# A decoder kernel: ten of 64 groups of gather weights multiplied on ScalarE, a reordered expert stage, and every returned tile scaled in place

## The edit

In the softmax stage ScalarE multiplies the last ten of the 64 groups of slot weights, one instruction for each group of 32 columns, and GpSimd the other 54. For the last two tiles GpSimd does the slot weights ahead of both folds. Behind the stage VectorE does the four clips ahead of the last tile's denominators, and then the statistics of the four blocks; TensorE transposes the four blocks and then does the four bias matmuls. Tile 0 of the combine is weighed, transposed and half copied ahead of the experts of block 3. In the combine all tiles are scaled in place in `EC` (before: the first three, the others into `slots`), its transposes use banks 2 to 5 and its results banks 6 and 7, and TensorE's program has every step written out instead of a loop. The loads for retention and for the last feed-forward wait for the transposes of the tiles whose place they take. TensorE's first step of retention stands ahead of its wait for the last copies. The change also drops a semaphore set beside the memset of a constant; the hunks for that are left out.

```diff
@@ -171,10 +171,7 @@
         bve, bnm, brs, bof = (sm[:, 32 + EC_N * i:32 + EC_N * (i + 1)] for i in range(4))
 
         NP = 5 * NE // 8
-
-        def in_place(t):
-
-            return isinstance(t, int) and t < 3
+        NA = 10
 
 
         off[0] = 0
@@ -371,15 +368,14 @@
 
             sp.wait_ge(c_np, (max(off_ret, off_attn) + E - 1) // E)
             sp.wait_ge(c_nv, (max(off_ret, off_attn) + E - 1) // E)
-            sp.wait_ge(c_tr, 4 * 3)
+            sp.wait_ge(c_tr, 4 * ((max(off_ret, off_attn) + E - 1) // E))
             sp.dma_start(decay, a["c_decay"]).then_inc(ld_ret, 16)
             sp.dma_start(wqkv, a["L1_attn_W_qkv"]).then_inc(ld_ret, 16)
             sp.dma_start(kvl, a["L1_attn_past_kv"].rearrange("h d e -> (h d) e")).then_inc(ld_ret, 16)
             sp.dma_start(gnw, a["L1_attn_gn_weight"].partition_broadcast(P)).then_inc(ld_ret, 16)
             sp.dma_start(gnb, a["L1_attn_gn_bias"].partition_broadcast(P)).then_inc(ld_ret, 16)
 
-            sp.wait_ge(c_np, NT)
-            sp.wait_ge(c_nv, NT)
+            sp.wait_ge(c_tr, 4 * NT)
             sp.dma_start(wf1, a["L1_ffn_W_fc"].rearrange("(c p) d -> p c d", p=P)).then_inc(ld_ffn, 16)
             sp.dma_start(wf2, a["L1_ffn_W_proj"]).then_inc(ld_ffn, 16)
             sp.dma_start(bfcr, a["L1_ffn_b_fc"].rearrange("(c p) -> p c", p=P), allow_slow_non_contiguous=True).then_inc(ld_ffn, 16)
@@ -498,8 +494,8 @@
             def slot_weights(t):
 
                 pool.wait_ge(e_rD, t + 1)
-                v = slots[:, t % 2, :].rearrange("p (n s) -> p n s", s=PS)
-                pool.tensor_tensor(v, v, bc(rD[:, t % 2, :].unsqueeze(2), PS), ALU.mult).then_inc(e_Dn, 1)
+                v = slots[:, t % 2, 0:(NE - NA) * PS].rearrange("p (n s) -> p n s", s=PS)
+                pool.tensor_tensor(v, v, bc(rD[:, t % 2, 0:NE - NA].unsqueeze(2), PS), ALU.mult).then_inc(e_Dn, 1)
 
             def shift_C(t):
 
@@ -521,11 +517,15 @@
             shift_C(0)
             at(xa0, NT)
             pool.wait_ge(x_ready, LN_MOE)
-            for t in range(1, NT + 1):
+            for t in range(1, NT - 1):
                 slot_weights(t - 1)
-                if t < NT:
-                    shift_C(t)
+                shift_C(t)
                 fold_C(t - 1)
+            slot_weights(NT - 2)
+            shift_C(NT - 1)
+            slot_weights(NT - 1)
+            fold_C(NT - 2)
+            fold_C(NT - 1)
 
 
             for b in range(4):
@@ -545,13 +545,8 @@
             def combine(j, par):
                 t = 2 * j + par
                 if ok(t + 2):
-                    if num(t) and t == 1:
-                        pool.wait_ge(y_mm, 4)
-                    if not (num(t) and t < 2):
-                        pool.wait_ge(c_tr, 4 * t + 4)
                     v = tile(EC, t + 2).rearrange("p (n s) -> p n s", s=PS)
-                    dst = v if in_place(t + 2) else slots[:, par, :].rearrange("p (n s) -> p n s", s=PS)
-                    pool.tensor_tensor(dst[:, 0:NP, :], v[:, 0:NP, :], mid(tile(rC, t + 2), NP), ALU.mult).then_inc(c_np, 1)
+                    pool.tensor_tensor(v[:, 0:NP, :], v[:, 0:NP, :], mid(tile(rC, t + 2), NP), ALU.mult).then_inc(c_np, 1)
                 if ok(t):
                     ln_rstd(LN_MOE + t, par, 1)
             steps(pool, combine, last=NT - 2)
@@ -865,6 +860,14 @@
                     act.wait_ge(e_log, 4 * t + b + 3)
                     act.copy(lgc[:, t % 2, E // 2 + 512 * b:E // 2 + 512 * b + 512], bank[:, LB + b, :]).then_inc(e_lgc, 1)
 
+            def slot_weights(t):
+
+                act.wait_ge(e_rD, t + 1)
+                for n in range(NE - NA, NE):
+                    v = slots[:, t % 2, PS * n:PS * n + PS]
+                    ins = A(v, v, ACT.Identity, scale=rD[:, t % 2, n:n + 1])
+                ins.then_inc(e_Da, 1)
+
             copy_xT(0)
             copy_A(0)
             at(xa0, NT - 1)
@@ -878,6 +881,7 @@
                 A(EC[:, t, :], EC[:, t, :], ACT.Exp).then_inc(e_expC, 1)
                 if t + 1 < NT:
                     copy_B(t + 1)
+                slot_weights(t)
                 if t + 2 < NT:
                     copy_A(t + 2)
 
@@ -896,16 +900,16 @@
             xtl_T(3)
 
 
-            act.wait_ge(y_out, 4)
-
             def combine(j, par):
                 t = 2 * j + par
                 if ok(t + 1):
+                    if num(t) and t == 0:
+                        act.wait_ge(y_mm, 4)
                     for b in range(2):
                         act.wait_ge(c_tr, 4 * (t + 1) + b + 1)
                         if b == 0 and not (num(t) and t < 1):
                             act.wait_ge(c_y, t)
-                        act.copy(slotsT[:, 1 - par, 4 * b:4 * b + 4, :], bank[:, b, :].rearrange("p (c n) -> p c n", c=4)).then_inc(c_ca, 1)
+                        act.copy(slotsT[:, 1 - par, 4 * b:4 * b + 4, :], bank[:, 2 + b, :].rearrange("p (c n) -> p c n", c=4)).then_inc(c_ca, 1)
             steps(act, combine, last=NT - 2)
 
 
@@ -937,7 +941,7 @@
                     if not (num(t) and t < 2):
                         act.wait_ge(r_sel, t - 1)
                     act.copy(rpo[:, par, :, :], bank[:, 6, :].rearrange("p (r n) -> p r n", r=4)).then_inc(r_po, 1)
-            act.wait_ge(r_eps, 1)
+            act.wait_ge(set_p, 1)
             at(retention, -2)
             at(combine, NT - 1)
             at(retention, -1)
@@ -1263,13 +1267,14 @@
                     maxima(t + 1, 1)
                     shift_D(t + 1, 1)
             sums_C(NT - 2)
-            sums_C(NT - 1)
-
-
-            bst = lny[:, :, :, :].rearrange("p b j n -> p (b j n)")[:, 0:EC_N * 6].rearrange("p (c n) -> p c n", n=6)
             for b in range(4):
                 dve.wait_ge(y_xt, b + 1)
                 TS(xtl[:, 4 * b:4 * b + 4, :], bank[:, ACC[b], :].rearrange("p (c n) -> p c n", n=D), -33000.0, 65000.0, ALU.max, ALU.min).then_inc(y_clip, 1)
+            sums_C(NT - 1)
+
+
+            bst = lny[:, :, :, :].rearrange("p b j n -> p (b j n)")[:, 0:EC_N * 6].rearrange("p (c n) -> p c n", n=6)
+            for b in range(4):
                 dve.wait_ge(y_bt, b + 1)
                 for c in range(4 * b, 4 * b + 4):
                     ins = dve.bn_stats(bst[:, c, :], bank[:, 2 + b, P * (c % 4):P * (c % 4) + P])
@@ -1280,31 +1285,39 @@
                 ins.then_inc(y_mv, 1)
 
             dve.wait_ge(e_rC, NT)
+
+            def weigh(t):
+
+                v = tile(EC, t).rearrange("p (n s) -> p n s", s=PS)
+                TT(v[:, NP:NE, :], v[:, NP:NE, :], mid(tile(rC, t), NE - NP), ALU.mult).then_inc(c_nv, 1)
+
+            def weights_T(t, par):
+
+                for b in range(2, 4):
+                    dve.wait_ge(c_tr, 4 * t + b + 1)
+                    if b == 2 and not (num(t) and t < 2):
+                        dve.wait_ge(c_y, t - 1)
+                    dve.tensor_copy(slotsT[:, par, 4 * b:4 * b + 4, :], bank[:, 2 + b, :].rearrange("p (c n) -> p c n", c=4)).then_inc(c_cv, 1)
+
+            weigh(0)
+            weigh(1)
             for b in range(4):
+                if b == 3:
+                    weights_T(0, 0)
                 dve.wait_ge(y_mm, b + 1)
                 dve.tensor_copy(Yt[:, 4 * b:4 * b + 4, :], bank[:, ACC[b], :].rearrange("p (c n) -> p c n", n=D)).then_inc(y_out, 1)
 
             def combine(j, par):
                 t = 2 * j + par
-                if ok(t + 2):
-                    if num(t) and t == 1:
-                        dve.wait_ge(y_mm, 4)
-                    if not (num(t) and t < 2):
-                        dve.wait_ge(c_tr, 4 * t + 4)
-                    v = tile(EC, t + 2).rearrange("p (n s) -> p n s", s=PS)
-                    dst = v if in_place(t + 2) else slots[:, par, :].rearrange("p (n s) -> p n s", s=PS)
-                    TT(dst[:, NP:NE, :], v[:, NP:NE, :], mid(tile(rC, t + 2), NE - NP), ALU.mult).then_inc(c_nv, 1)
-                if ok(t + 1):
-                    for b in range(2, 4):
-                        dve.wait_ge(c_tr, 4 * (t + 1) + b + 1)
-                        if b == 2 and not (num(t) and t < 1):
-                            dve.wait_ge(c_y, t)
-                        dve.tensor_copy(slotsT[:, 1 - par, 4 * b:4 * b + 4, :], bank[:, b, :].rearrange("p (c n) -> p c n", c=4)).then_inc(c_cv, 1)
+                if ok(t + 2) and not (num(t) and t < 0):
+                    weigh(t + 2)
+                if ok(t + 1) and not (num(t) and t < 0):
+                    weights_T(t + 1, 1 - par)
                 if ok(t - 1):
                     ln_norm(LN_MOE + t - 1, 1 - par, t - 1, 1)
                 if ok(t):
                     dve.wait_ge(c_y, t + 1)
-                    ln_stats(LN_MOE + t, par, bank[:, 4 + par, 0:D], tile(X, t), 1)
+                    ln_stats(LN_MOE + t, par, bank[:, 6 + par, 0:D], tile(X, t), 1)
             steps(dve, combine, last=NT - 2)
 
 
@@ -1711,6 +1724,7 @@
             def gather_slots(t):
 
                 pe.wait_ge(e_Dn, t + 1)
```

(56 more changed lines are left out.)

## The computation

```python
logits = (einsum('tzd,ed->tze', x, phi_w) + phi_b).reshape(t, z, n, p)   # n = 64, p = 32
D = softmax(logits, axis=3)                    # over the 32 slots of an expert
C = softmax(logits, axis=2)                    # over the 64 experts
X_tilde = einsum('tznp,tzd->npd', D, x)        # gather: sum over all tokens
X_tilde = clip(X_tilde, -33000.0, 65000.0)
X_tilde = tanh((X_tilde - mean) * rsqrt(var + 1e-5))      # mean, var over d
Y_tilde = einsum('npd,ndH->npH', X_tilde, expert_w) + expert_b[:, None, :]
Y = einsum('tznp,npH->tzH', C, Y_tilde)        # combine
x = layernorm(x + Y)
# before it: a state-space layer and cross attention
# behind it: retention, cross attention, a quantized feed-forward
```

## Baseline

| | before |
|---|---|
| time, median of 3 | 1039.52 us |
| profiled execution, its time | 1039.93 us |
| its span in the trace | 1038.1 us |
| TensorE matmul busy | 860.9 us, 83% |
| VectorE busy | 777.2 us, 75% |
| GpSimd busy | 557.2 us, 54% |
| ScalarE busy | 497.2 us, 48% |
| mean granted clock of TensorE | 0.896 |
| chain that ended last, by engine | PE 36%, DVE 23%, issue 17%, POOL 16%, ACT 5% |

### One profiled run, no edit

One profiled execution on the slowest core, in us unless ns is written; L12 is line 12 of the kernel. 1 busy time (PEld: TensorE's weight loads), 2 busy tenths in 40 slices (PEclk: granted clock), 3 DMA queues, 4 the chain that ended last, 5 costly groups with the idle time before them and its releaser, 6 DMA issues.

```text
span 1038.1 us, 16005 instructions
## 1 busy us (share of the span) xinstructions
PE 860.9 (83%) x5450; PEld 516.7 (50%) x5458; DVE 777.2 (75%) x1174; ACT 497.2 (48%) x890; POOL 557.2 (54%) x456
## 2 busy tenths in 40 slices
PE   6949798988799986888888677998868858999775
PEld 3314343333566762223233237998546646777554
DVE  3756889988899965899999845996548874788623
ACT  3756676753676663454455522121212324677641
POOL 0345988973233322899999964775234522233222
PEclk9968999999999996788889878999868968899899
DMA  4200000000000000000000041101000000000001
GB/s 124 66 1 1 1 0 1 0 1 5 18 15 17 14 2 0 1 0 1 0 0 1 1 122 42 50 0 31 2 0 0 2 5 6 8 9 7 2 5 36
DMA packets 23326, 15.49 MB, mean 15 GB/s; under 512 B 9209, under 2 KB 19678, under 8 KB 23150
## 3 DMA queue, kind: packets, MB, share of 16 engines
q1 hardware_dynamic: 22846, 14.35, 5.2%
q10 hardware_dynamic: 432, 0.53, 0.2%
HBM read 13.81 MB, written 1.05 MB: 14 GB/s over the span
## 4 chain that ended last, share of the span: by engine, by line
PE 36%; DVE 23%; issue 17%; POOL 16%; ACT 5%; DMA 1%; DVEq 0%; POOLq 0%; ACTq 0%; another core or an unknown queue 0%; SPq 0%
POOL slots L502 4%; PE bank L1529 4%; POOL spare L515 3%; PE bank L1602 3%; DVE arena L1085 3%; PE bank L1793 3%; PE bank L1671 3%; POOL arena L507 2%; DVE arena L1154 2%; DVE spare L1085 2%; DVE slotsT L1085 2%; DVE arena L1156 2%; POOL spare L519 2%; PE bank L1785 2%; POOL slots L554 2%
## 5 line engine op out<-in xcount | busy, mean ns | idle before, releaser
L407 POOL TENSOR_SCALAR lnve<-lnmv 128x1 f32<-128x1 f32 (+1 forms) x72 | 21.3, 296 | 153.0 <-DVE lnmv L1008 153.0
L482 POOL TENSOR_TENSOR arena<-arena,hm 128x480 f32<-128x480 f32 x32 | 31.6, 986 | 132.2 <-ACT arena L825 132.2
L1154 DVE TENSOR_REDUCE arena<-bank 128x8 f32<-128x960 f32 x64 | 73.7, 1152 | 25.0 <-PE bank L1602 20.0
L432 POOL TENSOR_TENSOR arena<-slots,arena 128x2048 f32<-128x2048 f32 x16 | 72.1, 4526 | 36.4 <-ACT slots L754 23.6
L702 ACT ACTIVATE bank<-arena 128x508 f32<-128x508 f32 (+1 forms) x128 | 83.1, 685 | 9.0 <-DVE slotsT L1085 3.6
L804 ACT COPY arena<-bank 120x512 f32<-120x512 f32 x128 | 69.9, 606 | 31.6 <-PE bank L1623 31.1
L1715 PE MATMUL bank<-slots,X 128*128 128x512 f32 x128 | 73.6, 728 | 12.2 <-POOL slots L502 12.2
L1690 PE MATMUL bank<-phiT,xT 128*128 128x512 f32 x128 | 81.5, 723 | 0.7 <-DVE slots L1230 0.7
L1085 DVE TENSOR_TENSOR_SCAN arena<-bank,arena 128x1024 f32<-128x1024 f32 x32 | 71.7, 2272 | 12.9 <-ACT bank L702 10.6
L507 POOL TENSOR_TENSOR arena<-slotsT,mxp 128x2048 f32<-128x2048 f32 x16 | 72.4, 4525 | 12.7 <-DVE mxp L1219 12.7
L1156 DVE TENSOR_TENSOR arena<-bank,arena 128x960 f32<-128x960 f32 x64 | 74.1, 1158 | 2.2
(11 more groups left out here) (260 smaller groups left out, 2148.4 us busy)
## 6 DMA issues: line engine op xcount, KB each, us to landing
rC<-in_ctx SPq DMA_DIRECT2D x32, 60.0 KB, 1.8
arena<-in_x SPq DMA_DIRECT2D x4, 256.0 KB, 2.8
arena<-in_c_decay SPq DMA_DIRECT2D x1, 1024.0 KB, 4.9
out<-X SPq DMA_DIRECT2D x4, 256.0 KB, 2.3
rC<-in_mask_Bx1xSxS_ik SPq DMA_DIRECT2D x16, 60.0 KB, 1.8
arena<-in_L_attn_W_in ACTq DMA_DIRECT2D x1, 256.0 KB, 3.5
arena<-in_L_attn_conv_w ACTq DMA_DIRECT2D x1, 256.0 KB, 4.4
arena<-in_L_ffn_W_fc SPq DMA_DIRECT2D x1, 256.0 KB, 2.9
```

The source lines that it names most:

```text
L432: pool.tensor_tensor(hb[(2 * q + c) % 4].rearrange("p (s n) -> p s n", s=4), Bb[:, q % 2, :].rearrange("p (s n) -> p s n", s=4), mid(dtx_a ...
L1154: RED(m.rearrange("p b h n -> p b (h n)"), s, AX.X, ALU.max).then_inc(a_max, 1)
```

## A guess before measuring

The prediction took GpSimd to set the softmax stage's pace, VectorE close behind. Gains of 5 + 3.6 + 3 + 3.5 = 15 us off 1039.5 gave about 1024.5 us, range 1015 to 1034.

## On the chip

The edit saved 1.1% of the run time.

The changed kernel took 1028.06 us (median of 4; 1025.46 to 1028.89) against 1039.65 us (also a median of 4), a ratio of 0.9887 with a 95% interval of 0.9856 to 0.9919. The profiled execution took 1028.89 us, its span is 1027.1 us (before 1038.1), 11.0 us less. The forecast was 1024.5 us in 1015 to 1034.

A forecast was written before the change was run, and what follows sets the result against it.

The forecast's parts named there:

- The final gather starts 3.6 us earlier, without the fold of tile 14 ahead of it: Behind the last softmax tile: the final gather no longer waits for tile 14's fold, 2.37 + 1.27 = 3.6 us.
- Another 3 us before the experts of block 0 end, from the clips and the bias matmuls: Before block 0's experts end: clips run ahead of the last denominators, bias matmuls leave the path between blocks; 3 us.
- The last weight load stays on the path: At the last expert weights: their 6.36 us load stays on the path, the first returned tile transposed under it.
- 3.5 us behind the experts: After the experts: 5.05 us transposing of two tiles, with 1 us wait, halves and overlaps the copy of Y; 3.5 us.
- The combine keeps its pace, scaling in place brings nothing: Combine's steady state: its order stays, so scaling in place brings nothing; 1 us allowed either way.
- The split of the slot weights gains 0.3 of 0.57 us per tile, 5 us: Softmax stage: 0.57 us per tile leaves GpSimd, 0.3 of it counted as gain, about 5 us over 16 tiles.
- the bound of 2.7: ScalarE in the softmax stage: its ten 32-column instructions take at most 2.7 us per tile.
- the way to a slower kernel: Softmax stage: ten instructions delay logits copies and VectorE's maxima, tiles grow to about 13 us, 1045 us; slower 0.05.

## Review

### Why the prediction was right, and where it was not

The main cause of the measured outcome, 11.6 us less by the medians, 8.8 in a second timing and 11.0 in the two traces, is the new order between the softmax stage and the combine, in two halves of about 5 us each. With the order of the last folds, clips, statistics and bias matmuls put back alone the kernel took 1033.97 us, and with the first tile of the combine put back behind the experts alone 1033.64 us, against 1028.06 and 1031.17 us of the whole change in two timings and 1039 to 1040 us before. The intervals of these whole times touch (ratios 0.9906 to 0.9985 and 0.9905 to 0.9965 against 0.9856 to 0.9919 and 0.9867 to 0.9935), so the sizes rest on the traces: with the old order behind the softmax stage the stretch from GpSimd's slot weights of tile 14 to the end of the experts of block 0 is 35.0 us instead of 30.7, and with the first tile of the combine late the stretch from the last experts to the first residual add is 10.7 us instead of 5.5. Over all eight kernels profiled, the first stretch took 30.3 to 31.0 us in the five executions with the new order and 35.0 to 36.0 us in the three with the old one; the second took 5.5 to 6.1 us in the five with the early tile and 10.4 to 11.5 us in the three without.

Point by point:

- *The final gather starts 3.6 us earlier, without the fold of tile 14 ahead of it.* Right. Counted from GpSimd's slot weights of tile 14 it started after 15.4 us before (601.58 - 586.17) and after 11.8 us now (600.02 - 588.23). Without the split it is 11.8 us too, so the 3.6 us are those of the order. The rows of the two gathers (the kernel before first):

```profile
601.58 5.17 PE L1715 MATMUL bank<-slots,X 128*128 128x512 f32 x8 [5.81 <-POOL slots L502]
...
600.02 5.37 PE L1729 MATMUL bank<-slots,X 128*128 128x512 f32 x8 [2.16 <-ACT slots L868]
```

- *Another 3 us before the experts of block 0 end, from the clips and the bias matmuls.* Right in mechanism, too large: from the start of that gather the experts end after 20.6 us before and 18.9 us now, 1.7 us. All four statistics wait behind the last tile's denominators, which end at 608.73 us, and GpSimd's four small steps and tanh follow.
- *The last weight load stays on the path.* Right: 6.36 us before, 6.37 after, and 7.70 in another execution of the changed kernel. The transposes of tile 0 fit beside it (622.98 to 624.95, while the load lands at 625.4).
- *3.5 us behind the experts.* Right in mechanism, too small: 10.4 us became 5.5, 4.9 us. Two sizes were off. I put the wait ahead of the transposes at 1 us, and it was 1.7 (630.77 to 632.49). I took half of the 5.05 us for the tile that remains, and it took 1.90. The granted clock is part of this: the 5.05 us ran at a mean of 0.72 behind 1.76 us in which TensorE stood idle, the 1.90 us at 1.00. Where the first tile was late again, the same two tiles took 5.32 us at 0.68. In the second profile of the changed kernel the one tile took 2.49 us at 0.75, and the whole stretch 6.1 us.
- *The combine keeps its pace, scaling in place brings nothing.* The traces do not speak against it: from the first to the last of its 16 residual adds it took 88.7 us before and 89.3 us after. In one further execution of the old combine it was 87.0 us, in five of the new one 86.4 to 88.0, so a gain of 1 us would not show among them. No run has the scaling in place, the banks or the unrolled program alone.
- *The split of the slot weights gains 0.3 of 0.57 us per tile, 5 us.* This is the step that failed in the profiled execution, where 13 tiles took 160.4 us instead of 157.5. I spread the gain evenly over the tiles. The ten multiplies take 2.23 us, within the bound of 2.7. That bound was ten times the 268 ns of a copy of 128 columns, and it held only because they overlap: one multiply of 32 columns takes 311 ns. But ScalarE does them ahead of the copy of xT, the transposed input tile. Where that copy is late TensorE waits for it, the maxima follow late, and the tile takes 13.7 to 13.9 us; all other tiles take 11.2 to 12.3. With the copy moved ahead of the multiplies 13 tiles took 153.4 us and none over 12.4. This is close to what the prediction named as the way to a slower kernel, multiplies that hold up the copies of the logits and through them the maxima; the late copy is one step earlier, that of xT. It hit five tiles of 13 and not all, or four if the first is left out, which is 13.9 us long without the split too. How many it hits is not fixed: another execution of the same kernel had two and took 154.7 us. By whole times the split alone gave 0.9965 (0.9940 to 0.9991), while the change without it took 1030.29 us, between the two timings of the whole. From these times I estimate that it gains between nothing and 4 us, and how much of the whole it makes stays open.

That the time lay so near the forecast is in part luck. Up to the slot weights of tile 14 the profiled execution lost 2.1 us where about 5 were to be won, and the stretch up to the experts gave 5.3 us instead of 6.6. Against that stood the stretch behind them with 4.9 us instead of 3.5, and two gains that were not forecast. One is 0.9 us at the last experts, whose matmuls took 1.08 us instead of 1.97 in that execution; in another of the same kernel they took 1.93, so this is no gain of the change. The other, 2.0 us behind the first residual add, lies in stages whose length differs by more than that between executions of the same work (395.0 and 402.0 us from there to the end in two executions of the changed kernel). TensorE's first retention step, which now stands ahead of a wait, lies there too, and no run tests it alone.

On the price of the small instructions the Trainium skill's page "ScalarE: Activation LUTs", section "What ACT_TABLE_LOAD costs", gives about 280 ns and 0.833 ns a column for an ACTIVATE with one pointer operand, and an overlap of about 93 ns back to back; as an estimate from it, 32 columns cost 307 ns, about 0.21 us apart. The trace agrees: 311 ns each, ten in 2.23 us.

### What to carry to other kernels

When work moves to an engine that is half idle, look at its place in that engine's program and not only at its length: here ten multiplies of 2.23 us ahead of a copy of 0.25 us made tiles of 13.8 us beside those of 11.2, and behind the copy they made none. Between two stages with different limits look for what the last items wait on without needing it (a fold ahead of the last multiply, a transposing that could run under a weight load). The fold gave its full 3.6 us once, whatever the pace of the stages; the clips and bias matmuls gave 1.7 us of 3, because another wait, for the last denominators, then ended last. Where executions scatter by 10 us, a part worth 3 us is judged by its own stretch in several traces, not by one time.

### What the runs showed of the hardware

The length of a stage whose work no variant touches differs between executions, and goes together with TensorE's granted clock. The retention stage, from its first to its last expansion of q on GpSimd, in the kernel before and with the split alone:

```profile
725.47:827.00 101.53, 82.12 (x872) 60.80 (x875) 67.67 (x142) 22.86 (x82) 40.20 (x80) 0.84 0.00 1
```

```profile
720.97:816.10 95.13, 74.28 (x869) 55.02 (x871) 68.97 (x142) 22.88 (x82) 40.26 (x80) 0.91 0.00 1
```

The work is the same and GpSimd is busy for 40.2 us in both, but the stage took 101.5 us at a mean granted clock of 0.84 and 95.1 us at 0.91. Between them lie the kernel without the split (96.6 us at 0.89) and the changed kernel (99.8 us at 0.86); a second execution of the changed kernel took 102.7 us at 0.82. That spread of 7.6 us is more than any single part of this change is worth, and about two thirds of the 11.4 us by which ten executions of one kernel scattered (1023.54 to 1034.94 us); a difference of 2.0 us there is therefore not credited to the change. In the softmax stage the clock went between its levels of 2.4 and 1.2 GHz in step with the tiles: in the kernel before, tiles at a mean of 1.00 and 0.71 took turns, and those at 0.71 were the shorter ones (11.7 against 12.3 us), so a tile's own mean clock did not tell its length. Three executions with the same stage (the changed kernel and both variants that left the stage alone) showed the same list of tile lengths, 160.4 us in all, and a fourth showed another, 154.7.
